# Token experts of a mixture-of-experts layer: from every expert on every token to rows routed through a DRAM table

## What was changed

Each token is given two rows in a DRAM table `routed`, in the regions of its two experts (4096 rows each). The gate of a batch computes, besides the weights, each token's rank in its experts' regions (a running count on GpSimd and two matmuls), and GpSimd scatters the normalised rows there with eight indirect DMAs per batch, 128 rows each. In the outer stage the regions are filled once from the input, so that every row is defined. VectorE then computes a table of 39 blocks of 256 rows: expert and first row. Each block is loaded, transposed, put through one expert (whose first weight is loaded from DRAM for each block, into one of three slots, while the second stays in SBUF), gets its bias, and is stored over its own rows. Before and during layer 1's attention, each token's two rows are fetched with indirect DMAs and added to the stream with their weights. The projections of layer 1's first batch are now computed after the token stage. The wait counts of the later stage are shifted, as it shares semaphores.

```diff
+        BLK = 2 * P
+        NBLK = (NB * S * 2 + E * (BLK - 1)) // BLK
+        REGION = NB * S
+        ROWS = E * REGION + (NBLK - NB * S * 2 // BLK) * BLK
+        WSLOT = 3
+        routed = nc.dram_tensor("routed_rows_dram", [ROWS, P], F32, kind="Internal").ap()
...
@@ SyncE
-            sp.dma_start(w1_sb[:, :, :], e_w1[0].rearrange("e d f -> d e f")).then_inc(s_w, 16)
...
+            def fill_block(j):
+                e = sp.value_load(blk_expert[0:1, j:j + 1], min_val=0, max_val=E - 1)
+                wait(sp, tok["hidden"], (j - WSLOT + 1) * FC)
+                sp.dma_start(blk_w1[j % WSLOT], e_w1[0, bass.ds(e, 1), :, :].rearrange("o d f -> (o d) f"))\
+                    .then_inc(w1_loaded[j % WSLOT], 16)
+                r = sp.value_load(blk_row[0:1, j:j + 1], min_val=0, max_val=ROWS - BLK)
+                if j == 0:
+                    sp.wait_ge(x_rows_out[0], FILLED + SCATTERED)
+                    sp.wait_ge(x_rows_out[1], SCATTERED)
+                wait(sp, tok["blk_T"], j - 1)
+                sp.dma_start(blk_x[j % 2].rearrange("p (s d) -> p s d", s=2),
+                             routed[bass.ds(r, BLK), :].rearrange("(p s) d -> p s d", s=2)).then_inc(x_loaded[j % 2], 16)
+
+            def store_block(j):
+                r = sp.value_load(blk_row[0:1, j:j + 1], min_val=0, max_val=ROWS - BLK)
+                sp.wait_ge(tok["y_ready"], j + 1)
+                sp.dma_start(routed[bass.ds(r, BLK), :].rearrange("(p s) d -> p s d", s=2),
+                             blk_y[j % 2].rearrange("p (s d) -> p s d", s=2)).then_inc(y_rows_out[j % 2], 16)
+
+            fill_block(0)
+            fill_block(1)
+            for j in range(NBLK):
+                if j + 2 < NBLK:
+                    fill_block(j + 2)
+                store_block(j)
...
@@ GpSimd
+            def fill_region(b):                      # after each batch of the outer stage
+                pool.dma_start(routed[bass.ds(b * REGION, REGION), :].rearrange("(p r) d -> p (r d)", p=P),
+                               x_in.rearrange("b (p r) d -> (b p) (r d)", r=NB * S // P)).then_inc(x_rows_out[0], 16)
+            def fetch(b):
+                wait(pool, tok["place_now"], b + 1)
+                wait(pool, tok["finished"], b)
+                for m in range(2 * TC):
+                    pool.indirect_dma_start(out=fetched[:, m, :], out_offset=None, in_=routed[:, :],
+                                            in_offset=bass.IndirectOffsetOnAxis(ap=place_now[:, m:m + 1], axis=0))\
+                        .then_inc(tok["fetched"], 16)
...
+                            if k == 9 and ph is layer[1] and cur and not (isinstance(i, int) and i >= 2 * NB - 3):
+                                fetch(i + (3 - NB))
...
+            def route_scatter(b):
...
+                for c in range(TC):
+                    for m in range(2):
+                        pool.indirect_dma_start(
+                            out=routed[:, :], in_=seq_xn[b % 2][:, c, :], in_offset=None,
+                            out_offset=bass.IndirectOffsetOnAxis(ap=place_all[:, b * TC + c, m:m + 1], axis=0))\
+                            .then_inc(x_rows_out[b % 2], 16)
+            route_rstd(0)
+            for b in range(NB):
+                if b + 1 < NB:
+                    route_rstd(b + 1)
+                route_gap(b)
+                route_before(b)
+                route_scatter(b)
+            for n in range(2):
+                pool.wait_ge(y_rows_out[n], 16 * ((NBLK + 1 - n) // 2))
+            fetch(0)
+            fetch(1)
+            fetch(2)
             for piece in READY:
                 ready1(piece, NB, 0)
...
@@ ScalarE
+            for j in range(NBLK):
+                e = act.value_load(blk_expert[0:1, j:j + 1], min_val=0, max_val=E - 1)
+                wait(act, tok["expert_out"], j - 1)
+                for f in range(FC):
+                    act.wait_ge(tok["hidden"], j * FC + f + 1)
+                    act.activation(blk_hid[j % 2][:, f, :], HB[f][:, 0:BLK], ACT.Gelu,
+                                   bias=cols[:, bass.ds(e * FC + (B1 + f), 1)]).then_inc(tok["gelu_done"], 1)
+                if j + 1 < NBLK:
+                    blk_affine(j + 1)
...
@@ VectorE
+            for b in range(NB):
+                if b + 1 < NB:
+                    route_stats(b + 1)
+                    route_normalise(b + 1)
+                route_gate(b)
...
+            for j in range(NBLK):
+                e = dve.value_load(blk_expert[0:1, j:j + 1], min_val=0, max_val=E - 1)
+                dve.wait_ge(tok["expert_out"], j + 1)
+                wait(dve, y_rows_out[j % 2], j // 2 * 16)
+                dve.tensor_tensor(blk_y[j % 2].rearrange("p (s d) -> p s d", s=2),
+                                  YB[j % 2][:, 0:BLK].rearrange("p (s d) -> p s d", s=2),
+                                  b2_all[:, bass.ds(e, 1), :].to_broadcast([P, 2, P]), ALU.add).then_inc(tok["y_ready"], 1)
+            place_of(0)
+            for b in range(2):
+                finish_tokens(b)
+                dve.wait_ge(tok["finished"], b + 1)
+                place_of(b + 1)
...
@@ TensorE
+            def blk_T(j):
+                wait(pe, tok["blk_hT"], j)
+                pe.wait_ge(x_loaded[j % 2], (j // 2 + 1) * 16)
+                for s_ in range(2):
+                    ins = pe.transpose(MA[:, s_ * P:(s_ + 1) * P], blk_x[j % 2][:, s_ * P:(s_ + 1) * P], ident[:, :])
+                ins.then_inc(tok["blk_T"], 1)
+
+            def blk_down(j):
+                e = pe.value_load(blk_expert[0:1, j:j + 1], min_val=0, max_val=E - 1)
+                pe.wait_ge(tok["gelu_done"], (j + 1) * FC)
+                wait(pe, tok["y_ready"], j - 1)
+                for s_ in range(2):
+                    for f in range(FC):
+                        ins = pe.matmul(YB[j % 2][:, s_ * P:(s_ + 1) * P], blk_hid[j % 2][:, f, s_ * P:(s_ + 1) * P],
+                                        w2_sb[:, bass.ds(e, 1), f, :].rearrange("p o d -> p (o d)"),
+                                        start=(f == 0), stop=(f == FC - 1))
+                ins.then_inc(tok["expert_out"], 1)
...
+            blk_T(0)
+            for j in range(NBLK):
+                pe.wait_ge(tok["blk_hT"], j + 1)
+                pe.wait_ge(w1_loaded[j % WSLOT], (j // WSLOT + 1) * 16)
+                for f in range(FC):
+                    wait(pe, tok["gelu_done"], j * FC + f - FC + 1)
+                    pe.matmul(HB[f][:, 0:BLK], blk_w1[j % WSLOT][:, f * P:(f + 1) * P], blk_hT[j % 2],
+                              start=True, stop=True).then_inc(tok["hidden"], 1)
+                if j + 1 < NBLK:
+                    blk_T(j + 1)
+                if j:
+                    blk_down(j - 1)
+            blk_down(NBLK - 1)
```

More of the change, by code:

```diff
@@ L177, in adaln_block @@
         hid = [work[:, n * FC:(n + 1) * FC, :] for n in range(2)]
+        BLK = 2 * P
[3 more added lines that the diff above has]
+        WSLOT = 3
+        at = 2 * FC * BLK
+        blk_hid = [flat[:, n * FC * BLK:(n + 1) * FC * BLK].rearrange("p (f t) -> p f t", f=FC) for n in range(2)]
+        blk_w1 = [flat[:, at + n * FF:at + (n + 1) * FF] for n in range(WSLOT)]
+        at += WSLOT * FF
+        blk_x, blk_y, blk_hT = [[flat[:, at + (2 * m + n) * BLK:at + (2 * m + n + 1) * BLK] for n in range(2)]
+                                for m in range(3)]
+        assert at + 6 * BLK <= CAUSAL_AT[TC]
+        b2_all = qk_f[:, :].rearrange("p (e d) -> p e d", e=E)
         logits = sb("logits", [P, TC, E])
@@ L186, in adaln_block @@
         pick = [sb(f"pick{n}", [P, TC, E]) for n in range(4)]
-        combine = sb("combine", [P, TC, E])
-        combineT = av_sb[0][0:E, :]
+        chosen = sb("chosen", [P, TC, E])
+        before = sb("before", [P, TC + 1, E])
+        place = sb("place", [P, TC, E])
+        weight_all = sb("weight_all", [P, NB * TC, 2])
+        place_all = sb("place_all", [P, NB * TC, 2], I32)
+        place_f = sb("place_f", [P, TC, 2])
+        place_now = sb("place_now", [P, TC * 2], I32)
+        row0, row1 = av_sb[0][0:1, :], av_sb[1][0:1, :]
+        NTAB = 40
+        block_no = row0[:, 0:NTAB * E].rearrange("o (j e) -> o j e", e=E)
+        blk_rows = row0[:, 320:336]
+        upto = row0[:, 336:400].rearrange("o (a e) -> o a e", e=E)
+        count_row, blocks_row, ends_row = row0[:, 400:408], row0[:, 408:416], row0[:, 416:424]
+        tab_a, tab_b = row0[:, 424:464], row0[:, 464:504]
+        over = row1[:, 0:E * 16].rearrange("o (e k) -> o e k", e=E)
+        tri_mul = row1[:, 128:192].rearrange("o (a e) -> o a e", e=E)
+        past = row1[:, 192:192 + NTAB * E].rearrange("o (j e) -> o j e", e=E)
+        blk_expert = sb("blk_expert", [1, NTAB], I32)
+        blk_row = sb("blk_row", [1, NTAB], I32)
         seq_xn = [xn, y_sb]
@@ L473, in _ @@
             run0()
+            sp.wait_ge(layer[0].s["residual_done"], NB)
+            sp.dma_start(b2_all.rearrange("p e d -> p (e d)"),
```

(175 more changed lines are left out.)

246 lines of the change are left out of this document (84 added, 162 removed).

## The computation

```python
def _combine_weights(logits):
    vals, idx = jax.lax.top_k(logits, K)                 # K = 2 of E = 8
    w = jax.nn.softmax(vals, axis=-1)
    onehot = (idx[..., None] == jnp.arange(E)).astype(w.dtype)
    return jnp.sum(w[..., None] * onehot, axis=-2)

def _token_moe(h, gw, gb, w1, b1, w2, b2):               # layer 0: h is (8, 512, 128)
    cw = _combine_weights(h @ gw + gb)
    out = jnp.zeros_like(h)
    for e in range(E):
        out = out + _ffn(h, w1[e], b1[e], w2[e], b2[e]) * cw[..., e:e + 1]
    return out

for l in range(L):                                       # L = 2
    x = x + _attn(_ln(x, ln1_w[l], ln1_b[l]), ...)
    h = _ln(x, ln2_w[l], ln2_b[l])
    moe = _token_moe if l % 2 == 0 else _seq_moe
    x = x + moe(h, gate_w[l], gate_b[l], e_w1[l], e_b1[l], e_w2[l], e_b2[l])
```

## Baseline

| | before |
|---|---|
| time of the profiled execution's span | 1947.4 us |
| median of the timed runs | 1951.95 us |
| PE busy | 1786.4 us (92%) |
| DVE busy | 1200.1 us (62%) |
| ACT busy | 1039.2 us (53%) |
| POOL busy | 562.3 us (29%) |
| chain of waits, by engine | PE 79%, DVE 6%, issue 5%, DMA 4%, SyncE's queue 3%, ACT 2%, POOL 1% |
| from 1000 to 1355 us (token stage): PE busy, granted clock, DMA share | 355.00 us of 355, 1.00, 0.00 |
| DMA moved | 97.40 MB, mean 50 GB/s |

### Profiler output for the unedited kernel

One profiled execution on the slowest core, in us unless ns is written; L12 is line 12 of the kernel. 1 busy time (PEld: TensorE's weight loads), 2 busy tenths in 40 slices (PEclk: granted clock), 3 DMA queues, 4 the chain that ended last, 5 costly groups with the idle time before them and its releaser, 6 DMA issues.

```text
span 1947.4 us, 39726 instructions
## 1 busy us (share of the span) xinstructions
PE 1786.4 (92%) x11407; PEld 947.6 (49%) x11407; DVE 1200.1 (62%) x4108; ACT 1039.2 (53%) x2143; POOL 562.3 (29%) x654
## 2 busy tenths in 40 slices
PE   4899999999879999997999999999989999996798
PEld 2233333333334444443677777777734444443476
DVE  4888888888378888884222222222288898883334
ACT  1366666666636666765333433334346666664332
POOL 5112232213144445532100000000335455522022
PEclk9899999999979999999999999999989999997799
DMA  3821223331133333330000000000333333320232
GB/s 90 197 51 35 63 52 66 66 66 33 35 66 67 68 66 66 67 67 2 1 1 1 0 0 0 0 0 0 65 67 67 67 66 78 72 51 1 77 104 58
DMA packets 74538, 97.40 MB, mean 50 GB/s; under 512 B 11296, under 2 KB 65023, under 8 KB 69759
## 3 DMA queue, kind: packets, MB, share of 16 engines
q1 hardware_dynamic: 73726, 93.39, 21.6%
q0 software_dynamic: 640, 2.10, 0.4%
HBM read 54.79 MB, written 39.85 MB: 49 GB/s over the span
## 4 chain that ended last, share of the span: by engine, by line
PE 79%; DVE 6%; issue 5%; DMA 4%; SPq 3%; ACT 2%; POOL 1%; DVEq 0%; ACTq 0%; POOLq 0%
PE bank L1557 14%; PE bank L1564 14%; PE bank L1449 14%; PE bank L1464 14%; PE bank L1438 11%; PE bank L1405 4%; PE bank L1354 2%; DVE row_max L1054 2%; DMA stacks<-shift 1%; SPq L392 1%; PE bank L1425 1%; ACT work L788 1%; PE bank L1383 1%; DMA k_parts_dram<-k_parts 1%; PE bank L1369 1%
## 5 line engine op out<-in xcount | busy, mean ns | idle before, releaser
L788 ACT ACTIVATE work<-bank 128x512 f32<-128x512 f32 (+3 forms) x1536 | 675.0, 492 | 406.7 <-PE bank L1449 391.8
L1438 PE MATMUL bank<-stacks 112*128 112x512 bf16 (+3 forms) x1536 | 496.5, 336 | 42.9 <-DVE row_max L1051 15.0
L1051 DVE CUSTOM_DVE_ANT_0 bank<-bank,mask_q 128x512 f32<-128x512 f32 (+3 forms) x1024 | 479.7, 510 | 86.8 <-PE bank L1438 73.8
L1449 PE MATMUL bank<-stacks 128*128 128x512 bf16 (+3 forms) x1536 | 491.7, 334 | 36.9 <-ACT work L788 21.0
L1054 DVE TENSOR_REDUCE row_max<-bank 128x1 f32<-128x512 f32 x512 | 326.5, 681 | 76.1 <-PE bank L1438 73.1
L1449 PEld LDWEIGHTS bank<-stacks 128*128 128x128 bf16 x1536 | 152.5, 102 | 401.5 <-ACT work L788 305.5
L1464 PE MATMUL bank<-work,Vt 128*32 128x512 f32 (+3 forms) x3072 | 329.2, 500 | 7.1 <-ACT av_sb L794 3.0
L903 ACT ACTIVATE work<-bank,cols 128x512 f32<-128x512 f32 x256 | 176.0, 687 | 286.6 <-PE bank L1557 282.8
L1564 PEld LDWEIGHTS bank<-w_sb,work 128*128 128x128 f32 x2560 | 296.1, 192 | 26.5 <-issue 25.4
L1564 PE MATMUL bank<-w_sb,work 128*128 128x128 f32 x2560 | 299.3, 275 | 0.0
L1224 DVE SCALAR_TENSOR_TENSOR yr<-bank,combine,yr 128x128 f32 (+1 forms) x256 | 72.1, 344 | 343.9 <-PE bank L1564 343.9
(11 more groups left out here) (186 smaller groups left out, 1386.7 us busy)
## 6 DMA issues: line engine op xcount, KB each, us to landing
stacks<-q_parts_dram SPq DMA_DIRECT2D x48, 384.0 KB, 6.0
stacks<-k_parts_dram SPq DMA_DIRECT2D x48, 384.0 KB, 5.5
q_parts_dram<-q_parts SPq DMA_DIRECT2D x48, 192.0 KB, 2.8
w_sb<-in_L_ffn_e_w_dram SPq DMA_DIRECT2D x32, 256.0 KB, 3.0
q_parts_dram<-q_parts SPq DMA_DIRECT2D x48, 128.0 KB, 2.8
stacks<-shift SPq DMA_DIRECT2D x384, 2.0 KB
k_parts_dram<-k_parts SPq DMA_DIRECT2D x32, 192.0 KB, 5.2
k_parts_dram<-k_parts SPq DMA_DIRECT2D x32, 128.0 KB, 4.7
```

Of the source, the lines that this page charges most:

```text
L788: act.activation(probs(ph, step)[:, n, :], bank_k(ph, u)[:, 0:w], ACT.Exp, scale=SCALE).then_inc(s["exp_done"], 1)
L1051: dve.tensor_tensor_reduce(bank_q(ph, v)[:, 0:w], bank_q(ph, v)[:, 0:w], mask_q[:, S - w:S], 1.0, NEG, ALU.add, ALU.max, row_max[:, at:at ...
L1438: pe.matmul(bank_q(ph, v)[:, 0:w], Qs[q][h % 2][0:SHIFT_ROW, h // 2, c * P:(c + 1) * P], Ks[q][0:SHIFT_ROW, h // 2, 0:w], start=True, stop ...
L1449: pe.matmul(bank_k(ph, u)[:, 0:S - lo], Ks[q][:, h // 2, c * P:(c + 1) * P], Qs[q][h % 2][:, h // 2, lo:S], start=True, stop=True).then_in ...
```

## Expected

TensorE was taken to bound the old token stage, serial waits the new: 155 + 15 + 350 + 40 + 32 = 592 us against 493, about 100 more, plus 20 elsewhere. Forecast 2070 us, range 1950 to 2200.

## On the chip

The kernel now needs 9.3% more time.

The changed kernel takes 2134.12 us (median of 4 runs, 2132.23 to 2135.75) against 1950.55 us before on the same chip: a ratio of 1.0932, 95% interval 1.0912 to 1.0952. It is 9% slower. The span of its profiled execution is 2134.0 us, 186.6 more than the 1947.4 of the profile before.

What follows compares the result with a forecast made beforehand.

Steps and rivals of the forecast that it cites:

- block loop: Token stage: 39 blocks at a period of about 9 us each, 350 us of the forecast sum.
- layer 1 and the first stage: Fetches delaying GpSimd's masks in layer 1, and eight 2 MB fills loading DMA engines in the first stage: 20 us together.
- routing: Token stage: eight scatters at 1.2 us plus gate steps, some 19 us per batch, 155 us; block table and first load, 15.
- TensorE's saving: Token stage: TensorE's work falls from about 449 us to 39 half-width blocks of about 3.9 us, 152 us.
- The ring: Block period: store and loads issued 1.3 us, register loads 1.4, landing 3.0, transposes, down 1.8, vector add: about 9 us.
- Fetches and layer 1's start: Ahead of layer 1: two batches fetched serially 30 us, a third on GpSimd's queue 10, layer 1's own start 32.
- The other side: Block loop: overlapping register loads and landings give 6 us a block, scatters 1 us, ending near 1900 us; faster, chance 0.13.

## Looking back

### Why the prediction was right, and what it mis-sized

The direction was right and the time, 2134 us, lies inside the range of 1950 to 2200; the forecast of 2070 us was 64 us low. By stretch, the block loop took 34 us more than its term, layer 1 and the first stage together 36 more, and the sequence experts, which had no term, 5 more; routing took 8 less.

**The main cause** of the loss is the block loop: it is the largest of the items that a run could take away (206 us, against 73 for the scatters and 39 for the fetches in layer 1). Each block's row load was issued only after the result of a block three earlier had been stored, and TensorE transposes those rows before it finishes the block that the next store waits for. That ring took 10.2 us a block, 384.3 us for the loop. With the loads issued one block further ahead, and nothing else changed, a block took 4.5 us, the loop 176.1 us and the kernel 1927.6 us, 0.988 of the kernel before, where the change as made was at 1.093. So this order of issue alone decides between 9% slower and 1% faster. It is not more than 1% because nothing is hidden behind the blocks: routing and the fetches took 235 us in both kernels, with TensorE busy for 40 of them. With the quick loop the token stage takes 411 us instead of 493, and the other stages give 60 of these 82 us back.

**TensorE's saving.** The prediction put a block at 3.9 us of TensorE's time. With the ring gone it was busy for 156.6 us in 39 blocks, 4.0 us each: right.

**The ring.** The prediction described it step by step (one block's store, then the load of the block three further on, its landing, its transposes, a down product, the bias add) and gave 9 us a block, 350 us. Measured were 10.2 us in the steady state, 384.3 in all. The term that was mis-sized is the down product: it was taken at full clock, 1.8 us, and measured 3.79, since the granted clock of the stretch was 0.69, mostly at the lower of the two levels, 1.2 GHz. Before its transposes TensorE had waited about 3.1 us in each period for the load. With three unneeded matmuls put into that wait in each block, the clock was 0.97, down took 2.05 us, the loop 329.2 us and the kernel 2072.4 us, 62 less. "TensorE: Matmul & The Clock Gate" in the Trainium skill (Loop structure matters more than you think) warns of a loop with a long DMA wait before its matmuls, in which TensorE goes cold and the matmul then runs cold; the trace agrees, with 3.79 us cold against 1.95 warm for the same instructions. The transposes and the bias add had 1.5 us between them and took 1.57 with the gaps around them. In turn the landing was over-estimated, at 3.0 us for 2.42, and so was the issuing of DMAs, at 1.3 us for 0.95. The two register reads were right, 1.4 us given and 1.42 measured. So the 9 us came out 1.2 low through one large error and two small ones that went against it.

**Routing.** 155 + 15 = 170 us were given and 161.8 measured. No row had priced an indirect DMA; the guess of 1.2 us, three times the issue of a DMA by SyncE, had no reason behind its factor and stood against 1.27 us from one to the next, which is luck. With seven of eight scatters left out the kernel took 2060.7 us, about 73 less, so the reason, a later batch's rstd (the factor that the normalisation needs) behind eight scatters on one queue, holds too.

**Fetches and layer 1's start.** For three batches' fetches and the start of layer 1 after them, 40 + 32 = 72 us were given and 73.0 measured.

**Layer 1 and the first stage.** This is the term that was mis-sized most for its weight: 20 us were given to both, 47.3 and 8.7 measured. The reason given for it, that later fetches hold up GpSimd's masks, is right for most of it: each batch's eight fetches keep GpSimd for 10 us, and its causal masks wait behind them. TensorE waited up to 5.8 us at a time for a mask, 26.0 us in six such waits, and the clock of the stretch fell from 0.97 to 0.92. With seven of eight fetches left out in layer 1, its stretch was 388.1 us instead of 424.3, at 0.97; the cause of the 11 us left is open, with TensorE's waits for VectorE's row maxima at 20.5 us against 4.1 before. The 8.7 us of the first stage may be the eight 2 MB fills, but the stage ended between 925.7 and 936.8 in the profiles of kernels that do not differ in it, and no run left the fills out, so that stays open. So do the 4.6 us of the sequence experts.

**The other side.** The prediction named a loop of 6 us a block with scatters at 1 us, ending near 1900 us, as the way to a faster kernel. Its own terms do not give that: 3 us less in 39 blocks and 0.2 us less in 64 scatters are 130 us, which leaves 1940. With the earlier loads the loop took 4.5 us and the kernel 1927.6. The loop was even quicker than named, and the kernel later than 1900, as routing (162 us), the fetches (74) and layer 1 (+47) had kept their prices.

### What to carry to other kernels

When work is cut by making it irregular, price the loop that replaces it by its ring, not by the engine's work: find the wait that closes it (here a store waited for in the same queue that issues the next load) and ask how many blocks ahead the load is issued. One block more, with buffers that were already there, was worth 206 us of 2134. And GpSimd is busy with each indirect DMA that it issues, 1.27 us for 128 rows here, so nothing that other engines wait for should stand behind a batch of them on its queue.

### What the runs showed of the hardware

- A GpSimd indirect DMA of 128 rows of 512 bytes took 0.96 us on the engine (a scatter; 0.95 a gather) and 1.27 us from start to start (1.25). "DMA: Bandwidth & Descriptors" (SWDGE vs HWDGE vs iDMA) in the Trainium skill says that such DMAs are described by software on GpSimd; the trace agrees, with the indirect DMAs counted as 61.3 us of GpSimd's busy time for 64 fetches.
- In the loop in which TensorE was busy for 257 of 384 us the granted clock was 0.69 in the mean, a mix of its two levels with more of the lower, and in the same loop with 157 of 176 us busy it was 0.98. The same 16 records took 3.79 us in one and 1.95 in the other.
- Adding 2.7 us of unneeded matmuls to each of 38 blocks, in time in which TensorE waited, made the kernel 62 us faster (one run).
